# Gathers paced by the up steps, and the last of them issued in turn with the scatters

### What is the reference?

```python
x = x + ga * attention(layernorm(x) * (1 + ca) + sa)
h = layernorm(x) * (1 + cb) + sb                  # 4096 tokens of 128
pT = softmax(h @ Wg).T                            # 8 experts
sel = top_k(pT, cap)                              # cap = 512 tokens of each expert
tok2exp = argmax over the experts that selected the token (over all, where none did)
for e in range(E):
    out += where(tok2exp == e, weight, 0)[:, None] * (gelu(h @ W1[e]) @ W2[e])
x = x + gb * out
```

### What was edited?

The first 14 gathers are issued as before. From the 15th on, gather t waits until up step t - 14 (counted from 0) is done. From gather 20 (the 21st) on, POOL issues behind each gather the scatter of the tile 20 places before it, under the same wait for rows as before; the remaining 20 scatters follow at the end. Number and content of the transfers stay the same.

```diff
 AHEAD = 10
+FIRST = 14
+TURN = 20
 ACT_ROWS = 5
...
             for t in range(NP):
+                if t >= FIRST:
+                    gp.wait_ge(S["up_ready"], t - FIRST + 1)
                 gather(t)
-            for t in range(NP):
+                if t >= TURN:
+                    gp.wait_ge(S["sum_done"], t - TURN + E)
+                    scatter(t - TURN)
+            for t in range(NP - TURN, NP):
                 gp.wait_ge(S["sum_done"], min(t + E, NI))
                 scatter(t)
```

### Where does the old version spend its time?

The page is one execution under the profiler, slowest core; times in us unless marked ns, Lnnn a source line. Parts: engine busy times, 40 slices in busy tenths (PEclk is TensorE's granted clock), DMA queues, the critical chain, the costliest instruction groups (busy, mean ns, idle before and its releaser), DMA issues.

```text
span 239.3 us, 4481 instructions
## 1 busy us (share of the span) xinstructions
PE 182.5 (76%) x1161; PEld 143.7 (60%) x1161; DVE 179.2 (75%) x674; ACT 121.2 (51%) x390; POOL 142.8 (60%) x229
## 2 busy tenths in 40 slices
PE   0878898969799999957374679886689975998400
PEld 0635667947579888857224265654479755997300
DVE  1889987999999897899998988899317991654400
ACT  2159885446635889962886863223334421443100
POOL 7777400356536676664499970017777777777771
PEclk9999999999979999985578555999999998999955
DMA  5795000000010000000066234005347656455110
GB/s 174 260 285 162 3 0 1 3 0 1 0 47 0 0 4 0 1 3 0 0 177 183 87 90 125 3 1 157 106 114 207 201 154 204 151 166 166 47 55 22
DMA packets 22009, 20.09 MB, mean 84 GB/s; under 512 B 2464, under 2 KB 19360, under 8 KB 21984
## 3 DMA queue, kind: packets, MB, share of 16 engines
q1 hardware_dynamic: 19328, 14.29, 20.0%
q0 software_dynamic: 2240, 5.51, 7.8%
q10 hardware_dynamic: 416, 0.01, 0.1%
HBM read 13.51 MB, written 6.29 MB: 83 GB/s over the span
## 4 chain that ended last, share of the span: by engine, by line
PE 42%; DVE 34%; issue 7%; ACT 6%; POOL 5%; DMA 3%; DVEq 1%; POOLq 1%; SPq 0%
DVE scr L1279 6%; PE pH L952 5%; POOL out_dram L416 5%; PE pQ L859 4%; PE pQ L961 4%; PE pH L782 3%; DVE x_sb L1159 3%; PE pQ L793 3%; DVE t L1110 3%; PE pH L849 2%; PE pQ L666 2%; PE pQ L774 2%; DVE x_sb L1111 2%; DVE rows L1008 2%; DVE bn L1000 2%
## 5 line engine op out<-in xcount | busy, mean ns | idle before, releaser
L413 POOL DMA_INDIRECT rows<-table_dram,gidx x28 | 29.7, 1061 | 26.2 <-DVE gidx L1371 18.0
L416 POOL DMA_INDIRECT out_dram<-rows,gidx x28 | 27.4, 980 | 8.6 <-issue 6.7
L952 PE MATMUL pH<-x_sb,hid 128*128 (+1 forms) x140 | 23.9, 295 | 5.7 <-DMA hid<-in_L_ffn_W_dram 4.6
L632 ACT ACTIVATE u<-pH 128x256 f32<-128x256 f32 x35 | 13.4, 384 | 29.3 <-PE pH L952 28.6
L367 POOL TENSOR_TENSOR scr<-feat,z 128x512 f32<-128x512 f32 x8 | 9.6, 1202 | 25.9 <-DVE z L1138 25.9
L1420 DVE SCALAR_TENSOR_TENSOR t<-pQ,wslot,scr 128x128 f32<-128x128 f32 x35 | 12.1, 347 | 17.1 <-PE pQ L961 16.7
L952 PEld LDWEIGHTS pH<-x_sb,hid 128*128 128x128 f32 x140 | 19.0, 197 | 7.8 <-issue 7.2
L961 PE MATMUL pQ<-ew,u 128*128 (+1 forms) x140 | 22.8, 287 | 0.7 <-ACT u L632 0.4
L961 PEld LDWEIGHTS pQ<-ew,u 128*128 128x128 f32 x140 | 19.2, 199 | 2.4 <-issue 1.5
L518 ACT ACTIVATE sqj<-pQ 128x128 bf16<-128x128 f32 x60 | 15.9, 283 | 7.8 <-PE pQ L774 4.5
L289 POOL TENSOR_TENSOR yr<-yv,neghalf 128x4 f32<-128x4 f32 x16 | 17.2, 1074 | 1.3
(11 more groups left out here) (327 smaller groups left out, 522.0 us busy)
## 6 DMA issues: line engine op xcount, KB each, us to landing
hid<-in_L_ffn_W_dram SPq DMA_DIRECT2D x35, 128.0 KB, 2.3
table_dram<-x_sb SPq DMA_DIRECT2D x9, 256.0 KB, 2.8
x_sb<-in_L_attn_x_dram SPq DMA_DIRECT2D x8, 256.0 KB, 5.0
table_dram<-rows SPq DMA_DIRECT2D x7, 256.0 KB, 2.3
ew<-in_L_ffn_W_dram SPq DMA_DIRECT2D x2, 512.0 KB, 9.3
w1d<-in_L_ffn_W_dram SPq DMA_DIRECT2D x1, 1024.0 KB, 10.6
rows<-table_dram,gidx POOLq DMA_INDIRECT x28, 3.1
out_dram<-rows,gidx POOLq DMA_INDIRECT x28
```

Source lines behind the costliest of these rows:

```text
L413: gp.indirect_dma_start(row[:, t, :], None, table[:, :], bass.IndirectOffsetOnAxis(gidx[:, t:t + 1], 0)).then_inc(gathered[t], 16)
L416: gp.indirect_dma_start(out.rearrange("b l d -> (b l) d"), bass.IndirectOffsetOnAxis(gidx[:, t:t + 1], 0), row[:, t, D:2 * D], None).then_ ...
L952: mm = te.matmul(pH[i % 2][:, f * P:(f + 1) * P], wcur[:, i % RW, f * P:(f + 1) * P], xt[:, bass.ds(i - e, 1), :], start=True, stop=True)
```

### How long did it take before?

| what | value |
|---|---|
| time, median of 3 runs | 241.15 us (240.92 to 242.52) |
| the profiled execution's own time | 240.98 us |
| its span | 239.3 us |
| PE, DVE, ACT, POOL busy | 182.5, 179.2, 121.2, 142.8 us |
| gathers (L413) | 28, 29.7 us busy, 1061 ns each |
| scatters (L416) | 28, 27.4 us busy, 980 ns each |
| mean granted clock of TensorE | 0.885 |

### What was predicted before the run?

The prediction took POOL's own queue of 56 back-to-back issues to set the end, so an added wait counts in full. It summed 241.15 + 2.13 us of idle POOL to 243.3 us, range 242.3 to 244.8.

### Did it help?

Run time went up by 1.1%.

The changed kernel takes 243.59 us (243.41 to 244.57) against 241.01 us (240.59 to 242.52), ten runs each: a ratio of 1.0106, 95% interval 1.0087 to 1.0125, or 2.6 us slower. The forecast was 243.3 us, range 242.3 to 244.8. The profiled execution has a span of 241.8 us against 239.3.

The account below looks back on a forecast made before the run.

Parts of the forecast that it names:

- POOL sets the end, and a wait counts in full: POOL's queue of 56 back-to-back issues, gaps 0.30 us: claimed to set the end, so any added wait counts in full.
- The waits for up steps are free: Late gathers on POOL: waits should cost nothing; the seventh up step ends at 184.63, the 21st gather starts at 187.74.
- The size of the wait, 2.13 us: Before the first scatter, behind the 21st gather: start moves from 189.09 to 191.22 awaiting the eighth row, idling POOL 2.13 us.
- the sum: Whole kernel: 241.15 us plus 2.13 us of idle POOL gives 243.3 us.
- the slack and the last rows: TensorE's last steps held up some 5 us, but the last row, at 219.15, has 14 us before the last scatter.
- The way back to 241.3 us: Strongest not-slower case: later gathers fall to 0.95 us outside the dense stretch, returning up to 1.5; eighth row comes earlier.

### Why was the prediction right?

**The cause.** The kernel lost 2.6 us because POOL, which issues 28 gathers and 28 scatters back to back and ends last, was made to stand still once. Its first scatter was moved from behind the 28th gather to behind the 21st, and there the eight finished rows that it needs did not exist yet. POOL's idle time in front of it rose from 0.30 to 2.60 us. With this one wait put into the kernel before, and nothing else changed, the time was 243.2 us, against 241.0 without it. With the turns begun four gathers later, when the rows are there, it was 241.5 us, not told apart from the kernel before (ratio 0.9983 to 1.0032). Begun four gathers earlier, the wait was 8.42 us and the kernel took 249.17. The cost follows the wait, not the alternation.

**POOL sets the end, and a wait counts in full: right.** In the changed kernel, in the kernel before with the wait alone, and in the one whose turns begin behind the 17th gather, POOL's idle time rose by 2.25, 2.20 and 8.00 us, and the medians by 2.6, 2.2 and 8.2 us. None of the 35 to 39 issues from there on could make it up, because between them there is only the gap of 0.30 us.

**The waits for up steps are free: right.** The seventh up step ended at 184.48 us, and the 21st gather, which needs it, started at 187.62; with these waits alone, and no scatter moved, the time was 240.88 us.

**The size of the wait, 2.13 us: nearly.** The prediction has the 21st gather done at 188.76 us, where its row gives 188.78; nothing hangs on that, since the start at 189.09 was read from a row. It let the scatter start 0.13 us behind the row that frees it, a distance read where the row had merely ended within the gap. Where POOL really waits the gap follows the row: the row ended at 190.96 and the scatter started at 191.25, 0.29 us later. The idle time of 2.60 us, less the 0.30 that stand before every issue, makes the wait worth 2.30 us.

**Left out of the sum: the issue behind the wait.** It took 1.47 us where issues at that time take 1.03; with the wait alone it took 1.42. This accounts for 0.44 of the 0.52 us that issues grew. It goes with the place in VectorE's step at which the wait ends, as the last section shows. 2.30 + 0.52 - 0.05 of smaller gaps gives POOL's 2.77 us, against the 2.13 forecast.

**Partly luck: the size of the miss.** The loss was 2.6 us between the medians and forecast as 2.13, some 0.45 too little. The forecast came within 0.3 us because it was added to 241.15 us, the median of three runs, and ten runs gave 241.01. It gave "within 1%" 0.53 and "slower by over 1%" 0.43; the interval of 0.87% to 1.25% does not tell the two apart.

**Wrong without effect: the slack and the last rows.** The prediction took the row that ends at 219.15 us for the last one and gave it 14 us in hand. The last row of the kernel before ends at 226.28, 7.1 us ahead of the last scatter's start. And the late gathers did not hold TensorE up by 5 us: the last gathered tile was transposed at 212.97 us instead of 212.43, and the last row was done at 225.44, even earlier. That is no gain that can be put down to the change: with gathers held back the transfers thinned from 128 to 51 GB/s between 191 and 195 us, and the step that waited longest for its weights waited 2.98 us instead of 3.50, but with the wait alone it was 56 GB/s and 3.36 us, and with the waits for up steps alone 131 GB/s, 2.66 us and a last row at 225.84. The steps had slack and POOL had none, so the kernel lost either way.

**The way back to 241.3 us: closed.** It rested on shorter gathers once they fall outside the stretch in which VectorE adds up the dense tokens. Its "up to 1.5 us" was too much: in the kernel before the last seven gathers took 7.47 us, only 0.82 more than seven at 0.95. After the change the gathers from the 23rd on did take 0.97 to 1.12 us, but scatters moved into their place there and took as long. The order of the issues changes, their sum hardly does: it went up by 0.52 us, and in the kernel with the 8.42 us wait down by 0.17.

Open: the changed kernel's median lies 0.4 us above that of the wait alone, and its ten runs (243.41 to 244.57) all lie above the four of the wait alone (243.08 to 243.38), though the intervals of the ratios overlap. In the two profiles POOL's stretch is the same to 0.01 us, and the 0.3 us between the spans lie ahead of the first gather (160.30 against 159.99 us), where the kernels do the same. Four alternating pairs with no wait took 0.25 us more on POOL than before, but the waits for up steps, with nothing alternating, 0.12. Up to a few tenths of a microsecond may belong to the alternation; these runs do not show it.

### What carries over to other kernels?

Before work is moved forward in the queue of an engine that issues back to back, look up when its condition comes true: the queue stands still for the difference, and everything behind it stands still too, here the 22nd gather, whose up step was done by 185.53 us. If that engine ends last, the difference is most of the price (2.30 of 2.77 us here), to be read from two rows of the trace. Where the condition was already met, four gathers later, the turns cost nothing that could be told from the noise (ratio 0.9983 to 1.0032). A chain of waits that joins such an engine within its ordinary gap names a releaser that released nothing, so read the engine's own gaps.

### What did the runs show of the hardware?

POOL does not pass a waiting instruction. The 22nd gather's up step was done by 185.53 us, but it started at 193.02, behind the scatter that waited until 191.25. The Trainium skill says so in PSUM — Partial Sum Buffer, section Engine vs sequencer instructions: GpSimd's queue is strictly first in, first out. The trace agrees.

How long an issue takes goes with what VectorE does meanwhile. Gathers took 0.94 to 0.95 us between 170 and 178 us, where VectorE does nothing (0.00 of 8.00 us busy in the kernel before). Those begun between 185 and 192 us in that kernel, where VectorE is busy without a break (8.00 of 8.00 us from 184 to 192), took 1.02 to 1.04 us. In each of its steps there VectorE makes a copy for the dense tokens (COPY_PREDICATED, 0.71 to 0.74 us). The issues behind the waits of 2.60, 2.58 and 8.42 us took 1.47, 1.42 and 1.48 us. A pause is not needed for that: in the kernel before, a gather with the usual gap of 0.30 us took 1.48. These lines are from before the change, and then from after it:

```profile
183.25 0.73 DVE L1440 COPY_PREDICATED u<-wd,feat 128x512 f32<-128x512 int32 x1
183.28 1.48 POOL L413 DMA_INDIRECT rows<-table_dram,gidx  x1 [0.30 <-issue]
184.59 0.73 DVE L1440 COPY_PREDICATED u<-wd,feat 128x512 f32<-128x512 int32 x1
185.07 1.03 POOL L413 DMA_INDIRECT rows<-table_dram,gidx  x1 [0.30 <-issue]
...
191.16 0.71 DVE L1447 COPY_PREDICATED u<-wd,yd 128x512 f32<-128x512 int32 x1
191.25 1.47 POOL L418 DMA_INDIRECT out_dram<-rows,gidx  x1 [2.60 <-DVE rows L1435]
```

What the long ones share is their place in VectorE's step. They began 0.03 to 0.12 us behind the start of a copy, the short ones 0.47 to 0.49 behind it, and three that took 1.67 or 1.68 us began 0.17 ahead of it. In all six profiles each of them ended 0.77 to 0.86 us behind the copy's end. The wait puts its issue at the long place, since the copy starts 0.16 to 0.20 us behind the row that ends the wait. The Trainium skill, GPSIMD Engine Reference, section 8, Key points, says that GpSimd shares its SBUF interfaces with VectorE and contends with some of its instructions. The durations go with this, but no run here took VectorE's work away to show it.
